# A vision transformer layer on eight cores: fifteen filler matmuls given up

**Profiler page.** The page is one execution under the profiler, slowest core; times in us unless marked ns, Lnnn a source line. Parts: engine busy times, 40 slices in busy tenths (PEclk is TensorE's granted clock), DMA queues, the critical chain, the costliest instruction groups (busy, mean ns, idle before and its releaser), DMA issues.

```text
span 128.1 us, 3051 instructions; the slowest of 8 cores (126.0 to 128.1 us)
## 1 busy us (share of the span) xinstructions
PE 120.6 (94%) x1085; PEld 103.0 (80%) x1085; DVE 93.7 (73%) x348; ACT 73.2 (57%) x119; POOL 86.2 (67%) x127
## 2 busy tenths in 40 slices
PE   5959999999999999989999999999999999999970
PEld 2438999998999877857876796889989999999960
DVE  3002899999999999999999899988966489713220
ACT  4000000397578999999999959999414820552100
POOL 8980598897998668792458849949786519980000
PEclk9999999999999999999999999999999999999998
DMA  3999999960000000000000000000010002000111
GB/s 89 211 284 329 292 308 353 321 236 2 0 5 3 0 5 0 5 5 0 0 0 5 0 0 5 0 3 0 13 61 31 0 5 92 0 0 31 61 61 36
DMA packets 4542, 9.13 MB, mean 71 GB/s; under 512 B 520, under 2 KB 2088, under 8 KB 4528
## 3 DMA queue, kind: packets, MB, share of 16 engines
q1 hardware_dynamic: 4528, 8.95, 22.6%
HBM read 7.74 MB, written 1.20 MB: 70 GB/s over the span
## 4 chain that ended last, share of the span: by engine, by line
PE 79%; DVE 6%; DMA 5%; issue 3%; ACT 2%; SPq 0%; DVEq 0%; ACTq 0%
PE ring_ps L535 16%; PE ring_ps L557 15%; PE ring_ps L691 14%; PE ring_ps L679 12%; DMA first_sb<-in_first 5%; PE scores_ps L602 4%; PE ring_ps L618 3%; PE ring_ps L488 3%; PE ring_ps L521 3%; PE ring_ps L549 3%; PE ring_ps L550 2%; DVE prob L1051 2%; ACT relu L783 1%; PE ring_ps L651 1%; PE ring_ps L689 1%
## 5 line engine op out<-in xcount | busy, mean ns | idle before, releaser
L783 ACT ACTIVATE relu<-scores_ps,c_prob 98x1568 uint16<-98x1568 f32 x24 | 37.8, 1573 | 4.6 <-PE scores_ps L602 4.5
L831 POOL TENSOR_TENSOR rs<-mv,small_sb 128x1 f32<-128x1 f32 (+1 forms) x39 | 24.3, 628 | 17.0 <-DVE mv L974 17.0
L851 POOL TENSOR_TENSOR expd<-econst,below 128x8 f32<-128x8 f32 x13 | 21.6, 1685 | 5.9 <-DVE below L1091 5.9
L535 PE MATMUL ring_ps<-first_sb,x_sb 128*128 128x192 f32 x132 | 22.6, 328 | 0.0
L535 PEld LDWEIGHTS ring_ps<-first_sb,x_sb 128*128 128x128 f32 x132 | 21.4, 190 | 0.4
L1051 DVE TENSOR_SCALAR prob<-relu 98x1568 bf16<-98x1568 uint16 x24 | 13.8, 584 | 0.7 <-ACT relu L783 0.5
L711 ACT ACTIVATE wq_hi_a<-h_all 128x576 fp32r<-128x576 f32 x1 | 0.7, 682 | 21.2 <-DMA h_all<-in_raw 21.2
L1126 DVE SCALAR_TENSOR_TENSOR out_sb<-ring_ps,pmax,h_all 128x192 f32<-128x192 f32 (+1 forms) x13 | 5.3, 413 | 9.7 <-PE ring_ps L691 9.5
L964 DVE TENSOR_TENSOR y<-ring_ps,small_sb 128x192 f32<-128x192 f32 (+1 forms) x13 | 4.4, 347 | 10.6 <-DMA small_sb<-in_small 9.8
L835 POOL TENSOR_SCALAR nb<-mv,rs 128x1 f32<-128x1 f32 (+1 forms) x26 | 9.9, 382 | 2.7
L691 PE MATMUL ring_ps<-w_sb,hid_all 128*128 128x192 f32 x56 | 10.4, 330 | 0.0
(11 more groups left out here) (159 smaller groups left out, 337.5 us busy)
## 6 DMA issues: line engine op xcount, KB each, us to landing
x_sb<-in_x SPq DMA_DIRECT2D x11, 384.0 KB, 10.7
out<-out_sb SPq DMA_DIRECT2D x12, 96.0 KB, 1.7
first_sb<-in_first SPq DMA_DIRECT2D x3, 352.0 KB, 6.6
h_all<-in_raw SPq DMA_DIRECT2D x1, 768.0 KB, 9.5
h_all<-in_raw SPq DMA_DIRECT2D x1, 512.0 KB
w_sb<-in_w SPq DMA_DIRECT2D x1, 384.0 KB
small_sb<-in_small SPq DMA_DIRECT2D x1, 309.5 KB, 11.1
small_sb<-in_small SPq DMA_DIRECT2D x1, 288.5 KB, 9.2
```

The costliest lines, as they stand in the source:

```text
L535: last = pe.matmul(dst, x_sb[:, t % X_RING, j, :], we_of(j), start=j == 0, stop=j == KC - 1)
L783: act.activation(relu16[:, u % 2], scores_ps[0:KEYS, :, 0:2 * SEQ], ACT.Relu, scale=c_prob[0:KEYS, :]).then_inc(relu_out, 1)
L831: pool.tensor_tensor(rs[k][rows, t], mv[k][rows, t, 1:2], piece("halfneg")[rows], ALU.pow).then_inc(pool_rs[k], 1)
L851: pool.tensor_tensor(expd[:, t], econst[:, :], below[:, t], ALU.pow).then_inc(pool_exp, 1)
```

**Timings so far.**

| what | before |
| --- | --- |
| median of 3 runs | 129.41 us (129.13 to 129.9) |
| profiled execution, its own time | 129.87 us |
| its span on the slowest core (core 5) | 128.1 us |
| spans of the 8 cores | 126.0 to 128.1 us |
| busy TensorE matmuls / VectorE / ScalarE / GpSimd | 120.6 / 93.7 / 73.2 / 86.2 us |
| filler matmuls recorded on line 488 | 21 (18 into the ring, 3 into the scores' bank) |

**Computes.**

```python
h = tok(x)                  # 16x16 patches -> 192 channels, layernorm
h = h + attn(layernorm(h))  # 12 heads of 16; q, k, v clipped and rounded
h = h + ffn(layernorm(h))   # 8 experts of 64, one chosen per token

# in attn, for one image of 196 tokens
attn = fake_quant(einsum('bhnd,bhmd->bhnm', q, k) / N, s_attn, 0, 7)
out = fake_quant(einsum('bhnm,bhmd->bhnd', attn, v), s_after, -4, 3)
# in ffn
h = gelu(einsum('td,edr->ter', xt, w1) + b1) * onehot
out = (einsum('ter,erd->td', h, w2) + onehot @ b2) * route_prob_max
```

**Change tried.** Eight entries of the filler table go, fifteen matmuls in all: `turn2` 4, 5 and 6 (1, 4 and 1), `rows` 9 (1), `turn3` 1 and 3 (1 each), `scores` 16 (3) and `spread` 0 (3). The order of all other instructions stays, and so do the waits.

```diff
 FILL = {
-    ('embed', 1): 6, ('embed', 2): 1, ('turn2', 4): 1, ('rows', 9): 1, ('turn2', 5): 4,
-    ('turn2', 6): 1, ('project', 2): 2, ('heads', 4): 1, ('turn3', 1): 1, ('scores', 16): 3,
-    ('logits', 0): 2, ('spread', 0): 3, ('turn3', 3): 1,
+    ('embed', 1): 6, ('embed', 2): 1, ('project', 2): 2, ('heads', 4): 1, ('logits', 0): 2,
 }
```

**After the run.** Slower: a run takes 1.2% more time than it did.

The kernel took 130.63 us (median of 4 runs, 130.39 to 132.27) against 129.47 us before (129.13 to 129.9): slower, with a ratio of 1.0117, 95% interval [1.0074, 1.016].

A forecast was written before the change was run, and what follows sets the result against it. ScalarE and the loop of scores, relu and next scores were taken to bound the stretch, rather than TensorE. Of 3.3 us of fillers, 0.1 to 0.3 us would be gained: 129.2 us expected, range 128.3 to 130.9.

The forecast's parts named there:

- The sum at full clock: Of 3.3 us of fillers in TensorE's queue, little lies on the path; removing all fifteen gains 0.1 to 0.3 us.
- three of 0.9 to 1.1 us: Three idle stretches of some 0.9 to 1.1 us were to appear on TensorE in place of the fillers.
- the way to the other side: Pauses lower TensorE's clock, with half speed for a while after each: 131.4 us; slower by over 0.5% had chance 0.27.
- The place of one pause: Scores after 71.45 start 0.9 us earlier without four fillers, but their relu at 72.62 stands behind ScalarE's other copies.
- three relus: Relus at 59.97, 72.62 and 78.11, 1.57 us each, have no idle time ahead, so ScalarE works without a pause.
- the 0.61 us pause: TensorE's 0.61 us wait for VectorE's clip at 55.61, before the change; it did no harm to the clock.
- The rival: Two us of matmuls at half speed, once, after pauses lower TensorE's clock: 131.4 us; slower by over 0.5% had 0.27.

**Why the prediction was wrong.**

- **Main cause.** With the fillers gone from one place, TensorE waited 0.47 us ahead of some projections and the logits, and behind these its clock fell to half for about 3.4 us, on one core in four (8 of 32 core executions; 2 of 344 before). The time is that of the slowest of eight cores, and each of the four executions had at least one. On the six such cores that were traced, ScalarE's two relus around the dip stand 3.64 to 3.93 us apart instead of 2.43, and in one execution the cores that dipped had spans of 128.3 us and more, and the others 125.4 to 126.6. On one chip, the four fillers of this place put back alone gave 129.53 us with 1 dip in 80 core executions, the seven ahead of it alone 130.47 us with 16 in 80, and the four behind it alone 131.27 us with 9 in 32 (the kernel before: 129.65). On another, three of those four, which had stood right ahead of the scores step at 71.45 us, gave 129.61 us against 129.72 for the kernel before, with no dip in 80.
- **The sum at full clock was nearly right.** It held that 3.3 us of fillers lie beneath ScalarE's and VectorE's work, and that their removal gains 0.1 to 0.3 us. On a core at full clock the stretch from the first relu to the last shrank from 58.87 to 58.79 us, so by 0.08 us, and the fillers turned into waits of 0.87, 0.47 and 0.86 us, where three of 0.9 to 1.1 us were forecast. The time of 130.63 us lies inside the stated range of 128.3 to 130.9, but that does not bear the sum out: the time rose, by the lower clock that the prediction had named as the way to the other side.
- **The place of one pause was not followed.** The prediction let the scores behind the fillers at 71.45 us start 0.9 us earlier and looked only at their relu. It did not ask what TensorE does next: the projections behind those scores wait for VectorE's clip of the heads, which comes no earlier. So a wait of 0.47 us fell between the scores and the logits. Nor does ScalarE work on without a pause there, as the prediction read from three relus: the one that followed, on the same core of the kernel before, waited 1.48 us for TensorE's scores, so in this stretch TensorE set the pace.

```profile
75.67 1.57 ACT L783 ACTIVATE relu<-scores_ps,c_prob 98x1568 uint16<-98x1568 f32 x1 [1.48 <-PE scores_ps L602]
```

- **The step that failed: that the pauses would most likely leave the clock alone.** It rested on the 0.61 us pause of the kernel before, which did no harm. That was a single pause, with 24 matmuls of the heads and ten projections behind it, and no logits. The loss of clock came behind a wait of 0.47 us (on some cores also one of 0.23 us), eight projections, and 12 matmuls with outputs of 8 and 16 columns. The longer pause of 0.87 us at 62 us was not what mattered: with its seven fillers back the time was 130.47 us and 16 of 80 core executions dipped. Nor was the one of 0.86 us at 80 us: with the four fillers of that place back it was 131.27 us.
- **The rival was named, and its size was too large.** The prediction gave 0.27 to a slower time, and put matmuls at half speed at 2 us more, 131.4 us. The dip costs a core 1.2 to 1.5 us between the two relus, and 1.5 us from the first relu to the last (60.25 to 60.34 us on the six, 58.73 to 58.80 at full clock). The time moves by less, as the cores differ among themselves anyway: the slowest core of an execution had a median span of 128.8 us after the change (4 executions, each time a dipped core), and of 127.7 us in the kernel before (19 executions), 1.1 us less; the median time moved by 1.2 us.
- **What was not weighed is the maximum over eight cores.** A loss that a core suffers once in four executions shows in nearly all executions of eight cores: 4 of 4 after the change.
- The Trainium skill, "TensorE: Matmul & The Clock Gate", section "A second HAM failure mode: psum-queue depth-cycling", describes short but frequent pauses that make the clock swing. The trace agrees in that the pauses are short: no wait of TensorE between those scores and the dip exceeds 0.47 us. It shows no swing: each traced core that dipped did so once.
- **Open.** What makes the stretch thin enough, the wait or the few columns of the logits, was not separated. With no filler put back, but TensorE idle for 0.73 us ahead of those scores and not behind them, 4 of 80 core executions dipped: that hints that the place of the pause counts beside the amount of the missing work, but no run of the changed kernel on that chip is on record.

**What to carry to other kernels.**

A filler that hides in a wait costs next to nothing (here fifteen cost 0.1 us of the relus' 58.9) and may still hold the clock: before taking fillers out, look at what follows the wait that they leave, and put them back place by place. Here three of the fifteen were enough (129.61 us against 129.72, ratio 1.0004 [0.9958, 1.0049]), and the other twelve could go with no gain or loss in the time that these runs can tell. For a kernel on eight cores, read the granted clock of every core over several executions: a dip that one core in four shows was in four executions of four, and one that one core in five shows in 7 of 10.

**What the runs showed that was not expected.**

- Each dip in the traces is a single stretch of about 3.4 us at 0.50, which takes 1.3% off the core's mean clock (1.7 of 128 us); a mean clock of 0.972 to 0.974, which 9 of the 33 dipped cores without the fillers of that place had, would be two of them. No traced execution has such a core, so where a second dip lies is not known.
- Three fillers behind the scores at 71.45 us, in the wait itself, served as well as three ahead of them: 129.92 us and 129.61 us, with ratios of 0.9985 [0.994, 1.003] and 1.0004 [0.9958, 1.0049] to the kernel before.
